# Preparation of the second FFN stage four blocks later, a sum in two halves, the last tile's output in halves

### Which function is being tuned?

```python
def _layernorm(x, axis=-1, eps=1e-5):
    m = jnp.mean(x, axis=axis, keepdims=True)
    v = jnp.var(x, axis=axis, keepdims=True)
    return (x - m) / jnp.sqrt(v + eps)
...
def _L0_ffn_ref(hidden_states, W1, b1, W2, b2):
    h = jax.nn.relu(jnp.einsum('bsh,hi->bsi', hidden_states, W1) + b1)
    return jnp.einsum('bsi,ih->bsh', h, W2) + b2

x = L0_attn_hidden_states            # (4, 8192, 1024) float32
x = x + _layernorm(_L0_attn_ref(_layernorm(x, axis=-1), ...), axis=-1)   # 16 heads of 64, |i - j| <= 256
x = x + _layernorm(_L0_ffn_ref(_layernorm(x, axis=-1), ...), axis=-1)    # W1 (1024, 4096), W2 (4096, 1024)
```

### Which lines change?

Three things are changed. In the first FFN stage the preparation of the second stage begins at the 17th block instead of the 13th (of 32), with four blocks to a tile instead of five; in the later stages its place is the same. The sum of x and normed ctx (`ax`, one instruction over 1024 columns) becomes two instructions of 512 columns (`x0`, `x1`), and the slots of the preparation steps inside the attention part are listed by hand. For the last of the 32 output tiles the 64 matmuls run column half by column half, and the add of the bias, the statistics, the multiply-add, the bias activation and the store are each made in two halves.

```diff
--- before.py
+++ after.py
@@ -96,7 +96,10 @@
             stats(7) + apply(2) + kq(0, 2) + turned(2) + kq(1, 0) + kq(1, 1))
 
 
-PREP = ("a0", "a1", "am", "ax", "b0", "b1", "bn", "st")
+PREP = ("a0", "a1", "am", "x0", "x1", "b0", "b1", "bn", "st")
+
+
+PREP_SLOT = (4, 6, 7, 8, 9, 10, 12, 13, 15)
 
 
 def slot_order():
@@ -147,7 +150,7 @@
         s0 = 245 + 14 * k
         extra[s0 - 2].append(("ld", 0, k))
         for i, step in enumerate(PREP):
-            extra[s0 + 4 + (3 * i + 1) // 2].append((step, 0, k))
+            extra[s0 + PREP_SLOT[i]].append((step, 0, k))
     for i in range(16):
         for quarter in range(4):
             extra[50 + 11 * i + 3 * quarter - quarter // 3].append(("cast", i % 2 + 1, i // 2, quarter))
@@ -179,6 +182,9 @@
 W2_FIRST = [4 * k + i for k in (0, 2, 1, 3, 4, 5, 6, 7) for i in range(4)]
 
 
+LAST = 4 * NST - 1
+
+
 def ffn_order():
     order = []
     for s in range(NST):
@@ -189,15 +195,15 @@
                 order.append(("h", s, ci))
             if s > 0 and i == 1:
                 order.append(("f2", s - 1, 3))
-            step_of, m = (i - len(H_EARLY), 5) if s == 0 else (i, 8)
+            step_of, m = (i - len(H_EARLY) - 4, 4) if s == 0 else (i, 8)
             if s + 1 < NST and step_of >= 0:
                 k, r = divmod(step_of, m)
                 if r == m // 2:
-                    order += [(step, s + 1, k) for step in PREP[:4]]
+                    order += [(step, s + 1, k) for step in PREP[:5]]
                     if k < 3 or s + 2 < NST:
                         order.append(("ld", s + 1 + (k + 1) // 4, (k + 1) % 4))
                 if r == m - 1:
-                    order += [(step, s + 1, k) for step in PREP[4:]]
+                    order += [(step, s + 1, k) for step in PREP[5:]]
         if s + 1 < NST:
             order.append(("xt", s + 1))
         for tt in range(4):
@@ -593,6 +599,15 @@
                 if n >= 2:
                     pe.wait_ge(s_f0, n - 1)
                 ics = W2_FIRST if s == 0 else range(32)
+                if n == LAST:
+                    for eh in range(2):
+                        for ic in ics:
+                            mm = pe.matmul(ps_f[n % 2][:, 512 * eh:512 * eh + 512],
+                                           h_of(ic)[:, tt * 128:tt * 128 + 128],
+                                           w2_of(ic)[:, eh * 512:eh * 512 + 512],
+                                           start=(ic == 0), stop=(ic == 31))
+                        mm.then_inc(s_w, 1)
+                    continue
                 for i, ic in enumerate(ics):
                     if n == 0 and i % 4 == 0:
                         pe.wait_ge(s_w2[ic // 4], 16)
@@ -624,14 +639,16 @@
             elif kind == "am":
                 v.scalar_tensor_tensor(nma[:, n:n + 1], pmv[:, 0:1], -1.0, prs[:, 0:1],
                                        op0=ALU.mult, op1=ALU.mult)._wait_ge(s_p4, 2 * n + 1).then_inc(s_p5, 1)
-            elif kind == "ax":
-                v.wait_ge(s_x2[n % 2], 16 * (n // 2 + 1))
-                v.scalar_tensor_tensor(xt[:], cl[:], prs[:, 0:1], xt[:],
+            elif kind in ("x0", "x1"):
+                half = slice(0, 512) if kind == "x0" else slice(512, 1024)
+                if kind == "x0":
+                    v.wait_ge(s_x2[n % 2], 16 * (n // 2 + 1))
+                v.scalar_tensor_tensor(xt[:, half], cl[:, half], prs[:, 0:1], xt[:, half],
                                        op0=ALU.mult, op1=ALU.add)._wait_ge(s_p4, 2 * n + 1).then_inc(s_xa, 1)
             elif kind == "b0":
-                v.bn_stats(pst[:, 12:18], xt[:, 0:512])._wait_ge(s_xa, n + 1).then_inc(s_p1, 1)
+                v.bn_stats(pst[:, 12:18], xt[:, 0:512])._wait_ge(s_xa, 2 * n + 2).then_inc(s_p1, 1)
             elif kind == "b1":
-                v.bn_stats(pst[:, 18:24], xt[:, 512:1024])._wait_ge(s_xa, n + 1).then_inc(s_p1, 1)
+                v.bn_stats(pst[:, 18:24], xt[:, 512:1024])._wait_ge(s_xa, 2 * n + 2).then_inc(s_p1, 1)
                 v.bn_aggr(pmv[:, 2:4], pst[:, 12:24])._wait_ge(s_p1, 4 * n + 4).then_inc(s_p2, 1)
             elif kind == "bn":
                 v.scalar_tensor_tensor(pnm[:, 1:2], pmv[:, 2:3], -1.0, prs[:, 1:2],
@@ -722,6 +739,15 @@
                 f = f_sb[n % 2]
                 if n >= 2:
                     v.wait_ge(s_out[n % 2], 16 * (n // 2))
+                if n == LAST:
+                    for eh in range(2):
+                        half = slice(512 * eh, 512 * eh + 512)
+                        v.tensor_tensor(f[:, half], ps_f[n % 2][:, half], b2[:, half], op=ALU.add)._wait_ge(
+                            s_w, n + 1 + eh).then_inc(s_f0, 1)
+                        v.bn_stats(pst[:, 24 + 6 * eh:30 + 6 * eh], f[:, half])._wait_ge(
+                            s_f0, n + 1 + eh).then_inc(s_f1, 1)
+                    v.bn_aggr(pmv[:, 4:6], pst[:, 24:36])._wait_ge(s_f1, 2 * n + 2).then_inc(s_f2, 1)
+                    continue
                 v.tensor_tensor(f[:], ps_f[n % 2], b2[:], op=ALU.add)._wait_ge(s_w, n + 1).then_inc(s_f0, 1)
                 v.bn_stats(pst[:, 24:30], f[:, 0:512])._wait_ge(s_f0, n + 1).then_inc(s_f1, 1)
                 v.bn_stats(pst[:, 30:36], f[:, 512:1024]).then_inc(s_f1, 1)
@@ -733,6 +759,12 @@
                                        op0=ALU.mult, op1=ALU.mult)._wait_ge(s_f4, n + 1).then_inc(s_f5, 1)
                 v.tensor_tensor(fnm[:, n % 2:n % 2 + 1], pnm[:, 2:3], nma[:, n:n + 1], op=ALU.add)._wait_ge(
                     s_f5, 2 * n + 1).then_inc(s_f5, 1)
+                if n == LAST:
+                    v.wait_ge(s_xo, 16 * (n + 1))
+                    for half in (slice(0, 512), slice(512, 1024)):
+                        v.scalar_tensor_tensor(f[:, half], f[:, half], prs[:, 2:3], xo[:, half],
+                                               op0=ALU.mult, op1=ALU.add).then_inc(s_f6, 1)
+                    continue
                 v.scalar_tensor_tensor(f[:], f[:], prs[:, 2:3], xo[:], op0=ALU.mult, op1=ALU.add)._wait_ge(
                     s_xo, 16 * (n + 1)).then_inc(s_f6, 1)
 
@@ -830,6 +862,12 @@
                 a.activation(plv[:, 2:3], pmv[:, 5:6], ACT.Ln, bias=eps[:, 0:1])._wait_ge(s_f2, n + 1).then_inc(s_f3, 1)
                 a.activation(prs[:, 2:3], plv[:, 2:3], ACT.Exp, scale=-0.5)._wait_ge(s_f3, n + 1).then_inc(s_f4, 1)
                 a.wait_ge(s_f5, 2 * n + 2)
+                if n == LAST:
+                    for eh in range(2):
+                        half = slice(512 * eh, 512 * eh + 512)
+                        a.activation(f_sb[n % 2][:, half], f_sb[n % 2][:, half], ACT.Identity,
+                                     bias=fnm[:, n % 2:n % 2 + 1])._wait_ge(s_f6, n + 1 + eh).then_inc(s_f7, 1)
+                    continue
                 a.activation(f_sb[n % 2][:], f_sb[n % 2][:], ACT.Identity, bias=fnm[:, n % 2:n % 2 + 1])._wait_ge(
                     s_f6, n + 1).then_inc(s_f7, 1)
 
@@ -920,12 +958,12 @@
                 for u in range(8 * s + 5, 8 * s + 8):
                     sp.wait_ge(s_cd[u % 3], 16 * (u // 3 + 1))
             if n >= 1:
-                sp.wait_ge(s_xa, n)
+                sp.wait_ge(s_xa, 2 * n)
             sp.dma_start(cl[:], ctx_d[128 * n:128 * n + 128, :]).then_inc(s_cl, 16)
 
         def save(s, k):
             n = prep_no(s, k)
-            sp.dma_start(x2_d[128 * n:128 * n + 128, :], x2[n % 2][:])._wait_ge(s_xa, n + 1).then_inc(s_xs[n % 2], 16)
+            sp.dma_start(x2_d[128 * n:128 * n + 128, :], x2[n % 2][:])._wait_ge(s_xa, 2 * n + 2).then_inc(s_xs[n % 2], 16)
 
         def turn(s, k):
             n = prep_no(s, k)
@@ -985,10 +1023,16 @@
                 sp.dma_start(xo[:], x2_d[128 * n:128 * n + 128, :]).then_inc(s_xo, 16)
             elif kind == "f2":
                 n = 4 * s + it[2]
+                if n == LAST:
+                    for eh in range(2):
+                        half = slice(512 * eh, 512 * eh + 512)
+                        sp.dma_start(o_d[128 * n:128 * n + 128, half], f_sb[n % 2][:, half])._wait_ge(
+                            s_f7, n + 1 + eh).then_inc(s_out[n % 2], 16)
+                    continue
                 sp.dma_start(o_d[128 * n:128 * n + 128, :], f_sb[n % 2][:])._wait_ge(
                     s_f7, n + 1).then_inc(s_out[n % 2], 16)
-        for i in range(2):
-            sp.wait_ge(s_out[i], 16 * 2 * NST)
+        sp.wait_ge(s_out[0], 16 * 2 * NST)
+        sp.wait_ge(s_out[1], 16 * (2 * NST + 1))
 
     with nc.Block() as block:
         block.sync(sync_program)
```

### What does the profiler show before the change?

One profiled execution on the slowest core, in us unless ns is written; L12 is line 12 of the kernel. 1 busy time (PEld: TensorE's weight loads), 2 busy tenths in 40 slices (PEclk: granted clock), 3 DMA queues, 4 the chain that ended last, 5 costly groups with the idle time before them and its releaser, 6 DMA issues.

```text
span 1684.8 us, 29383 instructions; the slowest of 8 cores (1681.8 to 1684.8 us)
## 1 busy us (share of the span) xinstructions
PE 1624.2 (96%) x11460; PEld 740.9 (44%) x11460; DVE 929.9 (55%) x1529; ACT 713.6 (42%) x1005; POOL 370.1 (22%) x486
## 2 busy tenths in 40 slices
PE   3999999999999999989999999999999999999997
PEld 2354444444444444444444444444444444444443
DVE  3566777778787878885434435345254353343223
ACT  3465676767676666677322213113122131231111
POOL 2133445555555544455100000000000000000000
PEclk8899999999999999999999999999999999999999
DMA  9621484666658422455863523523434244342102
GB/s 214 117 68 33 89 136 72 109 103 88 126 82 126 71 60 67 138 170 170 249 144 95 138 75 101 124 82 115 104 109 117 76 125 101 101 106 70 50 12 75
DMA packets 140338, 177.20 MB, mean 105 GB/s; under 512 B 69680, under 2 KB 102576, under 8 KB 137904
## 3 DMA queue, kind: packets, MB, share of 16 engines
q1 hardware_dynamic: 126096, 135.48, 31.0%
q0 software_dynamic: 14112, 39.85, 13.8%
HBM read 132.31 MB, written 67.11 MB: 118 GB/s over the span
## 4 chain that ended last, share of the span: by engine, by line
PE 89%; DVE 4%; ACT 2%; DMA 2%; issue 2%; SPq 0%; DVEq 0%; POOL 0%; ACTq 0%; POOLq 0%
PE ps L600 26%; PE ps L581 24%; PE ps L562 12%; PE ps L553 7%; PE ps L518 5%; PE ps L456 5%; PE ps L490 4%; PE ps L501 4%; DVE neg_sb L673 1%; PE ps L533 1%; ACT pT_sb L788 1%; DMA xe_sb<-x 1%; PE ps L479 1%; DMA cl_sb<-ctx 1%; DMA wq_sb<-wq 1%
## 5 line engine op out<-in xcount | busy, mean ns | idle before, releaser
L581 PE MATMUL ps<-x2T_sb,w_sb 128*128 128x512 bf16 x1952 | 423.1, 379 | 3.8 <-ACT hb_sb L826 3.8
L788 ACT ACTIVATE pT_sb<-ps 128x1024 bf16<-128x1024 f32 x320 | 327.6, 1024 | 169.1 <-PE ps L501 123.9
L871 POOL TENSOR_TENSOR pT_sb<-pT_sb,masks_sb 128x512 bf16<-128x512 bf16 (+1 forms) x320 | 307.8, 962 | 264.4 <-ACT pT_sb L788 263.8
L673 DVE TENSOR_REDUCE neg_sb<-ps 128x2 f32<-128x1024 f32 (+2 forms) x256 | 305.3, 1192 | 106.5 <-PE ps L456 105.7
L581 PEld LDWEIGHTS ps<-x2T_sb,w_sb 128*128 128x128 bf16 x1952 | 190.6, 98 | 235.0 <-ACT hb_sb L826 4.8
L600 PE MATMUL ps<-w2a_sb,hb_sb 128*128 128x512 bf16 x1024 | 226.2, 379 | 0.0
L725 DVE TENSOR_TENSOR f_sb<-ps,b_sb 128x1024 f32<-128x1024 f32 x32 | 39.2, 1224 | 298.6 <-PE ps L600 298.6
L600 PEld LDWEIGHTS ps<-w2a_sb,hb_sb 128*128 128x128 bf16 x1024 | 100.2, 98 | 120.9
L562 PE MATMUL ps<-xnT_sb,wk_sb 128*128 128x512 bf16 (+1 forms) x576 | 143.2, 376 | 10.0 <-DMA wk_sb<-wk 7.0
L553 PE MATMUL ps<-wv_sb,xnT_sb 128*128 128x512 bf16 x544 | 138.3, 382 | 0.0
L456 PE MATMUL ps<-kT_sb,qT_sb 64*128 64x128 bf16 (+3 forms) x1216 | 124.9, 279 | 13.7 <-DVE neg_sb L673 11.6
(11 more groups left out here) (80 smaller groups left out, 1385.9 us busy)
## 6 DMA issues: line engine op xcount, KB each, us to landing
x_sb<-x SPq DMA_DIRECT2D x62, 512.0 KB, 5.0
ctx<-cx_sb SPq DMA_DIRECT2D x64, 256.0 KB, 3.0
cl_sb<-ctx SPq DMA_DIRECT2D x32, 512.0 KB, 4.8
x<-x_sb SPq DMA_DIRECT2D x32, 512.0 KB, 5.7
xo_sb<-x SPq DMA_DIRECT2D x32, 512.0 KB, 5.1
o<-f_sb SPq DMA_DIRECT2D x32, 512.0 KB, 3.6
w1b<-w POOLq DMA_DIRECT2D x32, 256.0 KB, 4.9
w2b<-w POOLq DMA_DIRECT2D x32, 256.0 KB, 5.2
```

Of the source, the lines that this page charges most:

```text
L581: mm = pe.matmul(ps_h[n % 4], w1[:, ci * 1024 + e8 * 128:ci * 1024 + e8 * 128 + 128], x2T[:, e8 * 512:e8 * 512 + 512], start=(e8 == 0), st ...
L673: v.reduce_max(nb[:, 2 * p:2 * p + 2], ps_S.rearrange("p (h k) -> p h k", h=2)[:, :, 0:n], axis=AX, negate=True)._wait_ge(s_S, pair_no(u, ...
L788: a.activation(pT[u % 2][:, 1024 * p:1024 * p + 1024], ps_T, ACT.Exp)._wait_ge(s_T, pair_no(u, p)).then_inc(s_ex, 1)
L871: g.tensor_tensor(part, part, mask, op=ALU.mult)._wait_ge(s_ex, pair_no(u, p)).then_inc(s_mk, 1)
```

### How fast was the old version?

| what | value |
|---|---|
| time, median of 3 runs | 1687.55 us (lowest 1686.58 us) |
| the profiled execution: time, span of its slowest core | 1686.34 us, 1684.8 us |
| spans of the 8 cores | 1681.8 to 1684.8 us |
| busy TensorE, VectorE, ScalarE | 1624.2 (96%), 929.9 (55%), 713.6 us (42%) |
| chain that ended last, by engine | TensorE 89%, VectorE 4%, ScalarE 2%, DMA 2%, issue 2% |
| chain, TensorE by line | L600 (`w2`) 26%, L581 (`h`) 24% |
| store of the output, 512 KB, issue to landing (median) | 3.6 us |
| store of ctx, 256 KB, issue to landing (median) | 3.0 us |

### What was expected?

TensorE was taken as the bound from the first FFN stage on, except two waits and the tail. Terms of 0.8, 2.25 and 0.4 us sum to about 3.5 us, from 1687.55 to 1684.1; predicted 1684.0 us, between 1680.5 and 1687.2.

### What happened to the run time?

Change in run time: -0.21%.

The changed kernel takes 1683.91 us, the kernel before 1687.68 us (medians of 20 runs each). The ratio is 0.9979 with a 95% interval of 0.9971 to 0.9987, so the kernel is 3.5 us (2.2 to 4.9 us) faster. Runs in which the cores of one die show a lower clock count in the medians of this document, but in no ratio and no mean.

A forecast was written before the change was run, and what follows sets the result against it.

The forecast's parts named there:

- The tail: Behind the last matmul: half the add and one statistics hidden 1.25 us, overlap 0.5, smaller store 0.5; 2.25 us together.
- The later preparation: First FFN stage: second ctx load moves to a quieter time, but most of 3.8 us of waits return; 0.8 us credited.
- The halved sum: Attention part: halving the sum shortens one VectorE block for four tiles; an estimated 0.4 us.
- The way to a slower kernel that the prediction named: First FFN stage: 9.6 us cycle squeezed into 7.1 makes TensorE wait 2.5 us for each of three tiles; 1689 us.

### Why was the prediction right, and which of its steps were not?

**The time.** 1684.0 us was predicted and 1683.91 us measured: the kernel is 3.5 us faster (ratio 0.9979, 0.9971 to 0.9987). The main cause is two parts of the change: output work moved under the last matmuls, and a ctx load moved behind most of the W2 loads. With the last tile's halves alone the kernel ran at 0.9989 of the time before (1.9 us), with the later preparation alone at 0.9991 (1.5 us), with the halved sum alone at 0.9999 (0.2 us). These add up to 3.6 us. Each interval reaches about 1.6 us to either side, so it is the traces, core by core, that settle the sizes.

**The tail: right.** The prediction let half of the bias add and one statistics go under the last matmuls (1.25 us), let multiply-add and activation overlap (0.5 us), and made the last store smaller (0.5 us), 2.25 us together. Measured, the time from the last matmul to the end falls from 9.1 to 7.1 us on every core, 2.0 us; on one core the three terms came to 1.1, 0.3 and 0.6 us.

**The later preparation: right sign, too small.** The prediction said that the second ctx load would move to a quieter time, but that four blocks per tile are shorter than the 9.62 us cycle of the one ctx buffer, so that "most of the 3.8 us should come back"; it credited 0.8 us. Measured with this part alone, 1.5 us in time and 2.6 us in the stretch from the first FFN block behind attention to the last matmul (868.1 to 865.5 us, mean of the cores). Two things were wrong in the step:

- About half of the waits came back, not most, and not from the spacing alone. Waits fell from 3.2 to 1.6 us on the mean of the cores. With the late W2 loads cut to 1/32 of their columns, TensorE did not wait at all, neither with the preparation where it was nor with it four blocks later, though with the later start one ctx tile still followed the other in 7.2 to 9.2 us, more than the 6.9 us of four blocks. So the 3.2 us in the kernel before were the W2 loads' doing: three loads of 1 MB are issued as attention ends, the second ctx load stands among them for 10.8 to 12.6 us, and VectorE, and ScalarE behind it, evict too late. Four blocks later most of that traffic has passed, and that load takes 3.9 to 6.5 us with this part alone (up to 7.4 us in the changed kernel). A last 1 MB of W2 is still in flight: on one core of the changed kernel the store of x2 issued at 820.1 us, beside it, held up the next load of x to 829.9 us, and with it the third ctx tile. That core waited 4.1 us in all, more than the 3.8 us before. That this last load by itself is the cause is argued from the times; only all four late loads were made small together.
- A wait costs more than its length. On four of the eight cores of the kernel before (one of eight when it was run again) the granted clock around the waits, 806 to 847 us, was 0.96 and not 1.00, and about 1.4 us more was lost than on the other cores; with the later preparation alone no core shows that.

The Trainium skill, page "DMA: Bandwidth & Descriptors", section "Issuing engines are not separate DMA queues", says that transfers issued by different engines run on the same 16 DMA engines and interleave. The trace agrees: the W2 loads are issued by GpSimd and the ctx load by SyncE, and still the one took 11.8 us beside the others.

**The halved sum: right in the time, for a reason that was not seen.** The prediction gave 0.4 us for a shorter VectorE block. The block did shorten a wait of TensorE (1.89 to 1.29 us), but the larger part is the clock. Behind the longer wait four of eight cores were granted the lower level for some microseconds, 1.4 us each, and a fifth lost as much a little later; with the halves no core did. That makes 1.2 us in the last 13 attention units on the mean of the cores; in the time only 0.2 us shows, and its interval excludes neither 0.4 nor 1.2 us.

**The sum came out so close by luck in part.** With the change the core spans fell by 4.5 us on the mean and the slowest core's by 3.3 us (runs not made side by side), because the slowest core now stands 3.7 us above the median core instead of about 2.4 us. So the gain per core was larger than the sum predicted, and late cores hid the rest. The prediction did not look at single cores. In the profiled execution of the changed kernel the late core lost 7 us at one place:

```profile
PE ps L507 <- issue: 4.4, 1, 4.4
```

(waits of TensorE between 705 and 730 us on core 7: who waited, for what, us in total, times, longest). It waited 4.4 us before the last of four matmuls, which has no semaphore to wait for, and then ran slower; the view by stretches of that core:

```profile
700.00:714.00 14.00, 13.38 (x153) 6.56 (x151) 11.12 (x21) 10.34 (x13) 7.36 (x10) 1.00 1.12 218
718.50:722.00 3.50, 3.48 (x28) 1.76 (x29) 0.99 (x1) 1.88 (x4) 1.15 (x1) 0.50 1.04 82
```

The granted clock is 0.50 behind the wait. No other core of that execution has it. One thing stands out in the DMA records: from 707.5 to 713.9 us, just before TensorE stood still, one 16 KB packet of instructions was under way for 6.4 us on this core, where the others took 1.0 to 1.8 us on that queue. Late instructions would explain the wait, but no run tested it, and packets of 4.0 to 5.5 us on that queue in other executions were followed by a wait of 0.7 us or by none. With the halved sum alone one core waited at the same matmul, for 0.28 us; with the whole sum none of 48 did. Whether the change makes such waits more frequent stays open.

**The way to a slower kernel that the prediction named**, three tiles that make TensorE wait 2.5 us each, did not occur. The core that waited most waited 4.1 us in all and not 7.5 us, and the mean core 1.9 us: the banks that TensorE fills ahead of the evictions presumably cover more lateness than the prediction counted on.

### What carries over to other kernels?

When a load on the critical path takes twice its usual time, look at which other loads were issued just before it, by any engine, and move the need for it behind them; here half of the waits stayed, because some of that traffic was still in flight. Count a wait of TensorE with the clock that it may cost behind it, and look at every core, since the slowest one is the time and only some cores lose the clock. Work behind the last matmul is hidden by nothing: halving it there paid 2.0 us on each core. In the first FFN stage a cycle of 7 to 9 us per tile, longer than the 6.9 us of the four blocks that it was given, cost TensorE nothing once the W2 loads were small.

### What was not expected of the hardware?

A wait of TensorE of 1.89 us was followed by a granted clock of 0.53 on core 5 and of 1.00 on core 0, in the same execution and at the same instruction; a wait of 1.29 us at that place was followed by 1.00 on core 5. The same instruction is not always as long: the sum of x and normed ctx took 2.08 us at 691 us and 1.28 us in the FFN part, a half of it 1.37 us at 690 us and about 0.7 us in the FFN part. The rows of GpSimd beside it, where it multiplies by the masks, show a pattern (kernel before, core 5):

```profile
658.73 1.28 DVE L629 SCALAR_TENSOR_TENSOR x_sb<-cl_sb,prs_sb,x_sb 128x1024 f32<-128x1024 f32 x1
659.12 1.89 POOL L871 TENSOR_TENSOR pT_sb<-pT_sb,masks_sb 128x512 bf16<-128x512 bf16 x1 [1.10 <-ACT pT_sb L788]
...
690.99 1.15 POOL L871 TENSOR_TENSOR pT_sb<-pT_sb,masks_sb 128x512 bf16<-128x512 bf16 x1 [0.53 <-ACT pT_sb L788]
691.14 2.08 DVE L629 SCALAR_TENSOR_TENSOR x_sb<-cl_sb,prs_sb,x_sb 128x1024 f32<-128x1024 f32 x1
```

Alone the mask product takes 1.15 us and the sum 1.28 us. Where the two meet, the one that starts second takes 0.7 to 0.8 us longer: the mask product at 659 us, the sum at 691 us. So the 2.08 us that led to the long wait of TensorE were in part a meeting with GpSimd. No run moved the one away from the other.
